# The last tile of a cross-attention and the first of a causal attention, interleaved

**Profiler page.** One profiled execution on the slowest core, in us unless ns is written; L12 is line 12 of the kernel. 1 busy time (PEld: TensorE's weight loads), 2 busy tenths in 40 slices (PEclk: granted clock), 3 DMA queues, 4 the chain that ended last, 5 costly groups with the idle time before them and its releaser, 6 DMA issues.

```text
span 1387.3 us, 30167 instructions
## 1 busy us (share of the span) xinstructions
PE 1242.2 (90%) x12514; PEld 834.5 (60%) x12514; DVE 821.8 (59%) x1817; ACT 657.2 (47%) x1110; POOL 165.0 (12%) x196
## 2 busy tenths in 40 slices
PE   5996997999999999999999999999977995449994
PEld 3674675555656666666666666666655663426663
DVE  2443885565467677767767776776754886302223
ACT  2331332333266666667666666766644552112221
POOL 0001321000010100101010010101002221221111
PEclk9998997899999999999999999999998998569998
DMA  7776000100190000000000000000004562021113
GB/s 296 276 292 204 1 1 0 48 0 0 51 252 26 26 26 16 11 26 25 26 26 26 13 14 26 26 26 1 1 17 119 202 205 83 23 69 46 43 39 110
DMA packets 46095, 94.31 MB, mean 68 GB/s; under 512 B 6834, under 2 KB 35890, under 8 KB 42644
## 3 DMA queue, kind: packets, MB, share of 16 engines
q1 hardware_dynamic: 42836, 86.68, 19.3%
q0 software_dynamic: 1872, 5.12, 1.0%
q10 hardware_dynamic: 1264, 0.72, 0.2%
HBM read 72.28 MB, written 20.23 MB: 67 GB/s over the span
## 4 chain that ended last, share of the span: by engine, by line
PE 66%; issue 17%; DVE 8%; ACT 3%; DMA 2%; POOL 2%; SPq 1%; POOLq 0%; DVEq 0%; ACTq 0%
PE psA L1831 10%; PE psS L1818 8%; PE psC L1845 7%; PE psD L1779 6%; PE psS L2105 6%; PE psD L1786 6%; PE psB L1831 4%; PE psB L1773 2%; PE psB L2123 2%; PE psC L2123 1%; PE psA L1533 1%; POOL moe_slots L636 1%; PE psS L1681 1%; DMA rel_scratch<-relbuf 1%; PE psB L1538 1%
## 5 line engine op out<-in xcount | busy, mean ns | idle before, releaser
L1221 DVE TENSOR_SCALAR_CACHE_REDUCE arena<-psS 128x1604 f32<-128x1604 f32 x128 | 234.0, 1828 | 160.4 <-PE psS L1818 160.3
L808 ACT ACTIVATE arena<-arena,least 128x1604 f32<-128x1604 f32 x128 | 209.0, 1633 | 29.2 <-DVE arena L1221 29.2
L1831 PEld LDWEIGHTS psA<-ident,arena 128*128 128x128 f32 x1024 | 114.6, 141 | 98.2 <-issue 68.6
L1831 PE MATMUL psA<-ident,arena 128*128 128x128 f32 x1024 | 162.6, 281 | 6.6 <-ACT arena L815 5.8
L815 ACT ACTIVATE arena<-psA 128x512 f32<-128x512 f32 x128 | 76.4, 597 | 108.5 <-PE psA L1831 108.5
L1818 PE MATMUL psS<-relbuf,region 32*128 32x400 f32 (+1 forms) x1024 | 122.2, 546 | 0.6 <-ACT relbuf L796 0.6
L1845 PE MATMUL psC<-arena 128*32 128x128 f32 (+1 forms) x3328 | 115.5, 275 | 1.0 <-DVE cT L1245 1.0
L1831 PE MATMUL psB<-ident,arena 128*128 128x128 f32 (+1 forms) x640 | 112.7, 274 | 0.0
L1779 PE MATMUL psD<-region,x_wk 128*32 128x401 f32 x984 | 105.5, 500 | 0.8 <-DVE arena L1215 0.7
L802 ACT ACTIVATE relbuf<-psD,x_k 128x401 f32<-128x401 f32 x120 | 71.4, 595 | 66.9 <-PE psD L1779 66.9
L1786 PE MATMUL psD<-x_wv,region 128*128 128x256 f32 (+1 forms) x390 | 101.5, 380 | 0.0
(11 more groups left out here) (359 smaller groups left out, 1973.9 us busy)
## 6 DMA issues: line engine op xcount, KB each, us to landing
arena<-in_ctx SPq DMA_DIRECT2D x8, 1664.0 KB, 6.9
arena<-in_ctxT SPq DMA_DIRECT2D x8, 1601.0 KB, 10.3
arena<-in_L_ffn_w SPq DMA_DIRECT2D x8, 1536.0 KB, 6.6
region<-in_ctxT SPq DMA_DIRECT2D x16, 600.0 KB, 4.1
moe_slots<-region SPq DMA_DIRECT2D x1, 9123.5 KB, 39.0
rel_scratch<-relbuf SPq DMA_DIRECT2D x18, 256.0 KB, 2.2
relbuf<-rel_scratch SPq DMA_DIRECT2D x64, 64.0 KB, 1.9
region<-in_ctxT SPq DMA_DIRECT2D x16, 200.5 KB, 2.5
```

The source lines that it names most:

```text
L808: act.activation(p4[p % 2], p4[p % 2], ACT.Exp, bias=least4[:, p % 2:p % 2 + 1], scale=-1.0, accum_out=total4[:, j, p:p + 1]).then_inc(sem ...
L1221: ts(p4[p % 2].rearrange("p (r k) -> p r k", r=QTR), psS[:, :].rearrange("p (r k) -> p r k", r=QTR)[:, :, 0:WQ], -1.0, None, ALU.mult, ALU ...
L1831: ins = pe.transpose((psA, psB)[g % 2][0:KEYS4[k], i_ * P:(i_ + 1) * P], p4[p % 2][:, k * P:k * P + KEYS4[k]], ident[:])
```

**Timings so far.**

| what | before |
|---|---|
| median of 3 runs | 1388.99 us (1388.01 to 1389.88) |
| the profiled execution | 1389.11 us, span 1387.3 us |
| TensorE matmul busy | 1242.2 us, 90% of the span |
| VectorE busy | 821.8 us, 59% |
| ScalarE busy | 657.2 us, 47% |
| GpSimd busy | 165.0 us, 12% |

**Computes.**

```
def _L0_xattn_ref(query, key, value, ...):
    q = einsum('bld,de->ble', query, Wq) + bq
    k = einsum('bld,de->ble', key, Wk) + bk
    v = einsum('bld,de->ble', value, Wv) + bv
    attn = softmax(einsum('bqe,bke->bqk', q, k), axis=-1)
    return einsum('bqk,bke->bqe', attn, v)

def _forward(x, ...):                       # the causal attention
    qs, ks = _heads(x @ wq_sem, sem_hd), _heads(x @ wk_sem, sem_hd)
    qg, kg = _rope(_heads(x @ wq_geo, geo_hd)), _rope(_heads(x @ wk_geo, geo_hd))
    v = _heads(x @ wv, v_hd)
    # null keys and value are put in front of ks, kg, v
    scores = qs . ks_full * sem_scale + qg . kg_full * geo_scale
    probs = softmax(where(mask, scores, NEG), axis=-1)
    return (probs . v_full) @ wo

x = x + _L0_xattn_ref(_layernorm(x), ctx_512, ctx_512, ...)
x = x + _L0_attn_ref(_layernorm(x), ...)
...                                         # four more blocks
```

**Patch.** The last tile of the cross-attention is taken out of `tile` and written out. The norm of causal tile 0 is computed by VectorE behind the answer of cross-attention tile 6, GpSimd's `rstd` for it comes ahead of `clear_values`, and TensorE turns it ahead of the last weighted sum. TensorE then issues the projections of causal tile 0 before it turns the last tile's answer (now through psD), and the values of tile 0 before it projects that answer. VectorE norms tile 1 before the rope of tile 0, and adds the last answer behind that rope. GpSimd's `clear_values` waits for the last scores and no longer for the last answer.

```diff
--- before.py
+++ after.py
@@ -537,7 +537,8 @@
             with pool.Fori(0, TILES) as t:
                 root(t + N1)
 
-            pool.wait_ge(sem("x1_done"), TILES)
+            root(N2)
+            pool.wait_ge(sem("x1_scores"), TILES)
             pool.wait_ge(sem("ld_const"), 7 * 16)
             clear_values(work2, 0)
 
@@ -547,9 +548,8 @@
                     ins = blockdiag(w["kbd"][:, 0, c], w["kT"][:, c, 0])
                 ins.then_inc(sem(pre + "_kbdG"), 1)
 
-            root(N2)
+            root(N2 + 1)
             key_blocks(work2, "a2", 0)
-            root(N2 + 1)
             for t in range(1, TILES):
                 if t + 1 < TILES:
                     root(t + (N2 + 1))
@@ -714,8 +714,13 @@
             with act.Fori(0, TILES // 2 - 1) as i:
                 for s in range(2):
                     tile(i, s, 2)
-            for s in range(2):
-                tile(TILES // 2 - 1, s, 1 - s)
+            tile(TILES // 2 - 1, 0, 1)
+            act.wait_ge(sem("ld_const"), 7 * 16)
+            act.activation(ident_r[:], ident[:], ACT.Copy)
+            act.activation(causal_r[:], causal[:], ACT.Copy).then_inc(sem("a2_mask"), 1)
+            copy_norm(N2, twice=True, ps=psD[:, D:2 * D])
+            act.wait_ge(sem("x1_oT_ps"), TILES)
+            act.activation(oT[:, 0, :], psD[:, 0:P], ACT.Copy).then_inc(sem("x1_oT"), 1)
 
 
             def attn_turned(w, pre, t, banks):
@@ -751,11 +756,7 @@
                 if t + 2 < TILES:
                     copy_norm(t + (N2 + 2), twice=True, ps=psD[:, D:2 * D])
 
-            act.wait_ge(sem("ld_const"), 7 * 16)
-            act.activation(ident_r[:], ident[:], ACT.Copy)
-            act.activation(causal_r[:], causal[:], ACT.Copy).then_inc(sem("a2_mask"), 1)
             act.wait_ge(sem("g_set"), 2)
-            copy_norm(N2, twice=True, ps=psD[:, D:2 * D])
             values(0, first=True)
             copy_norm(N2 + 1, twice=True, ps=psD[:, D:2 * D])
             for t in range(TILES):
@@ -1002,6 +1003,8 @@
                 ch.restart()
                 dve.wait_ge(sem("x1_o"), t + 1)
                 ts(onat[:, 0:P], psC[:, 0:P], rsum[:, s:s + 1], None, ALU.mult).then_inc(sem("x1_on"), 1)
+                if left == 1:
+                    norm(0, N2)
                 if left > 0:
                     turned(t + 1, 1)
                 dve.wait_ge(sem("x1_y"), t + 1)
@@ -1021,9 +1024,10 @@
             with dve.Fori(0, TILES // 2 - 1) as i:
                 for s in range(2):
                     tile(i, s, 2)
-            for s in range(2):
-                tile(TILES // 2 - 1, s, 1 - s)
-            dve.wait_ge(sem("x1_done"), TILES)
+            tile(TILES // 2 - 1, 0, 1)
+            ch(dve.reciprocal(rsum[:, 1:2], sums[:, 1:2]))
+            dve.wait_ge(sem("x1_o"), TILES)
+            ts(onat[:, 0:P], psC[:, 0:P], rsum[:, 1:2], None, ALU.mult).then_inc(sem("x1_on"), 1)
 
 
             def key_blocks(w, pre):
@@ -1091,10 +1095,11 @@
                 tt(onat[:].rearrange("p (h d) -> p h d", d=DH), vnx[:].rearrange("p (h d) -> p h d", d=DH),
                    bc(rsum[:, 0:H], 2, DH), ALU.mult).then_inc(sem("a2_on"), 1)
 
-            norm(0, N2)
-            queries_keys(0)
             dve.wait_ge(sem("xnT_ps"), N2 + 1)
             norm(1, N2 + 1)
+            queries_keys(0)
+            dve.wait_ge(sem("x1_y"), TILES)
+            tt(xt(TILES - 1), xt(TILES - 1), psC[:, D:2 * D], ALU.add).then_inc(sem("x1_done"), 1)
             for t in range(TILES):
                 tile(t)
             result(TILES - 1)
@@ -1580,12 +1585,8 @@
                                            ident[:])
                     ins.then_inc(sem("x1_pT"), 1)
 
-            def tile(i, s, left):
+            def weighted(i, s):
                 t = i * 2 + s
-                if left > 0:
-                    scores(*after(i, s, 1), t + 2 if left > 1 else None)
-                if left > 1:
-                    queries(t + 2)
                 pe.wait_ge(sem("x1_ptA"), t * 2 + 2)
                 pe.wait_ge(sem("x1_ptB"), t * 2 + 2)
                 pe.wait_ge(sem(f"ld_values1_{s}"), i * 16 + 16)
@@ -1594,6 +1595,14 @@
                         r = slice(j * LQ, (j + 1) * LQ)
                         ins = mm(psC[r, 0:DC], pt1[0:KEYS[k], k, r], c1[s][0:KEYS[k], j, k, :], start=k == 0, stop=k == KT - 1)
                 ins.then_inc(sem("x1_o"), 1)
+
+            def tile(i, s, left):
+                t = i * 2 + s
+                if left > 0:
+                    scores(*after(i, s, 1), t + 2 if left > 1 else None)
+                if left > 1:
+                    queries(t + 2)
+                weighted(i, s)
                 if left > 1:
                     width(t + 2)
                 pe.wait_ge(sem("x1_on"), t + 1)
@@ -1619,8 +1628,10 @@
             with pe.Fori(0, TILES // 2 - 1) as i:
                 for s in range(2):
                     tile(i, s, 2)
-            for s in range(2):
-                tile(TILES // 2 - 1, s, 1 - s)
+            tile(TILES // 2 - 1, 0, 1)
+            turn_norm(N2, psD[:, D:2 * D])
+            weighted(TILES // 2 - 1, 1)
+
 
 
             def values_of(ps, wv, k):
@@ -1708,13 +1719,17 @@
                     content(t + 1)
 
             pe.wait_ge(sem("ld_w2"), 8 * 16)
-            turn_norm(N2, psD[:, D:2 * D])
             projected(0)
+            pe.wait_ge(sem("x1_on"), TILES)
+            pe.transpose(psD[:, 0:P], onat[:, 0:P], ident[:]).then_inc(sem("x1_oT_ps"), 1)
             values_of(psS[:, 0:512], a2_wv, 0).then_inc(sem("a2_v"), 1)
+            pe.wait_ge(sem("x1_oT"), TILES)
+            mm(psC[:, D:2 * D], oT[:, 0, :], x1_wv, start=True, stop=True).then_inc(sem("x1_y"), 1)
             turn_norm(N2 + 1, psD[:, D:2 * D])
             pe.wait_ge(sem("a2_mask"), 1)
             mask(0)
             content(0)
+            pe.wait_ge(sem("x1_done"), TILES)
             for t in range(TILES):
                 tile(t)
             attn_turned_out("a2", TILES - 1, psD)
```

**Estimate beforehand.** The seam was taken as bound by a serial chain, not an engine's throughput. First scores 11.4 us sooner plus 1 to 2 us from the clock gave 1389.0 - 12.7 = 1376.3 us, between 1372.5 and 1380.5.

**After the run.** The kernel now needs 0.9% less time.

The kernel after took 1378.05 us (median of 5 runs, 1372.88 to 1379.79) beside 1389.70 us of the kernel before (5 runs, 1388.01 to 1390.06): ratio 0.991, 95% interval 0.9886 to 0.9933. In a second comparison, on another occasion, it took 1376.01 us beside 1391.47: ratio 0.9894 (0.9863 to 0.9926). So it is about 12 to 15 us faster.

The account below looks back on a forecast made before the run.

Parts of the forecast that it names:

- the answer's tail and two norms: Between the attentions: answer's tail and norm 0 stood from 111.1 to 118.26 us, norm 1 from 129.9 to 132.38; all leave the chain.
- first scores 11.4 us sooner: Causal attention's start: 111.3 + 3.9 + 2.8 + 3.0 = 121.0 us for the first scores instead of 132.38.
- the norm of causal tile 0 fits into the last softmax: Last cross-attention softmax: norm fits VectorE and ScalarE waits; its transposition costs TensorE some 0.5 us or less.
- should take about 3.9: Projections of causal tile 0: 3.78 and 2.23 us before, partly at low clock; about 3.9 us without it.
- Clock alone, the rival: Old order, idle stretches filled: gain mainly TensorE's clock, so most of 12 to 15 us, 1377 us or less; no chance given.
- may shrink towards half: First causal scores: they took 3.68 us and may shrink towards half as the low clock is met less.
- The 1 to 2 us put down for this: At the first scores: further gain from meeting the low clock less, 1 to 2 us more.
- The weights are no new wait: Ahead of the projections: last weight load issued at 99.7 us, landed 8.6 later, about 108.3, so no new wait.
- The gain reaches the end: Behind the first scores: every engine's order is the same, so the gain reaches the end, 1389.0 - 12.7 = 1376.3 us.
- The strongest way to end slower: Later matmuls, 989 us at 0.96 granted clock: a fall by 0.016 adds about 16 us, ending near 1392; slower with 0.03.

**Why the prediction was right, and where one step missed.**

The forecast was 1376.3 us, 12.7 less than before. Measured were 1378.05 in the first comparison (11.65 less) and 1376.01 in the second (15.5 less). Against the one profile of the kernel before, the two of the kernel after put the gain at 13.5 us at the seam and at 14.0 and 13.8 at the end of the span. That the forecast falls between the two differences of the medians is in part luck.

**The main cause is the shorter serial chain between the two attentions.** From the last maximum of the cross-attention to the first scores of the causal attention the kernel before took 31.11 us, the kernel after 19.43, twice: 11.68 us less. The forecast took the answer's tail and two norms off this chain and summed the projections, rope and key blocks that stay to first scores 11.4 us sooner. That the norm of causal tile 0 fits into the last softmax held: its transposition took TensorE 0.44 us, and the last weighted sum still started 6.67 us behind that maximum, 6.77 before. Three parts carry it, each shown by undoing it alone: the norm of causal tile 0 put back behind the last weighted sum delays the first scores by 5.87 us, the norm of tile 1 put back behind the rope by 2.47, the last answer's turn and projection put back ahead of the projections of tile 0 by 1.80; together 10.1 of the 11.68.

**How much of it is TensorE's clock.** With TensorE's idle stretches filled by idle transpositions the old order came to 28.19 us at full clock; the new order with the one wait ahead of its first scores filled came to 19.44. So at the full level on both sides order alone is worth 8.75 us, and 2.9 of the 11.68 are clock: mainly that the 32 projection matmuls no longer follow an idle TensorE and take 3.83 us instead of 5.81. That was in the forecast ("should take about 3.9"). Clock alone, the rival, took the old order only from 1390.14 to 1386.34 us.

**The step that missed** is the one on the first scores: that they "may shrink towards half" as the low clock is met less. They took 3.46 us against 3.68, since TensorE still waits about 3 us for the key blocks ahead of them; with that wait filled they took 1.94. The 1 to 2 us put down for this came from elsewhere: the second tile's scores fell from 3.29 to 1.94 us, and up to the norm of tile 3 the lead is 13.5 us. The amount was right by luck, its place was not. The filler did not help in the end: a low spell came 13 us later, and the time stayed (1375.91 beside 1376.01).

**The weights are no new wait**, as forecast: the projections start within 0.1 us of the last weighted sum's end. **The gain reaches the end**, as forecast: the lead is 14.6 us near 1028 us in the first profile of the kernel after and 14.5 in the second, and 14.0 and 13.8 at the end of the span. About 1 us of it was not forecast and arises in the first expert block; its cause is open. **The strongest way to end slower**, a denser start that costs granted clock later on, did not come: from 268 us to 1028 us the lead neither grew nor shrank (14.60 to 14.62 us in the first profile), and in the last 359 us the granted clock was 0.87 before and 0.87 and 0.86 in the two profiles after.

What stays open is the scatter of whole runs. The times of the kernel after lie between 1372.9 and 1379.8 us, those of the kernel before, over both later occasions, between 1384.3 and 1395.1. In the eight profiles taken, the stretch from near 1028 us to the end of the span took 358.4 to 364.2 us: 359.7 before, 360.3 and 360.4 after, the longest in the two kernels with fillers (364.2 and 362.9). There the profiles show TensorE's clock anywhere between 5 and 9 tenths, and it was not tried what sets it. That this is why the two comparisons put the gain at 11.7 and 15.5 us is likely and not shown, as the runs at the ends of the scatter were not profiled.

By the Trainium skill, page "TensorE: Matmul & The Clock Gate", section "The HAM clock gate (the "warmup" mystery)", the clock has two states, low after idleness and high after activity, and the monitor runs freely, not in step with the kernel. On the two states the traces agree: the granted clock of the kernel before is 0.50 at 118 to 122 us, behind 10 us in which TensorE was busy for 4.75; that of the kernel after is 1.00 over 108 to 118, where it was busy for 8.96. That the monitor runs freely no run here shows.

**What to carry to other kernels.**

At the seam of two stages, look for the work of the next stage that does not need the last tile: here the norm of tile 0 and its projections. Put that into the waits of the stage that ends, and let the last tile's tail run where the next chain is bound by another engine. Count idle TensorE time in front of its matmuls twice, once as the wait and once as the low clock behind it (here 5.81 us for 32 projection matmuls instead of 3.83), and judge a filler not by the instruction that it speeds but by the start of a tile two or three further on. Where whole runs scatter by more than the term in question, measure the distance between two fixed instructions in the traces.

**What the runs showed of the hardware.**

Undoing a single part cost more by tile 3 than at the first scores. With the norm of tile 1 put back behind the rope and key blocks the first scores came 2.47 us later and tile 3 4.8; with the last answer's turn and projection ahead of the projections of tile 0, 1.80 and 3.5; with the norm of tile 0 behind the last weighted sum, 5.87 and 8.9. Each time the low spell took in the next projections, 3.76 us for 16 matmuls instead of 2.03.

Filling a wait moved the low spell and did not remove it. In the old order with its idle stretches filled the first scores took 1.94 us instead of 3.68, and the second tile's 3.61 instead of 3.29. In the kernel after with one wait filled the first scores took 1.94 us instead of 3.46, and the second tile's 2.87 instead of 1.94.

VectorE's scaling of 128x256 took 0.61 us where GpSimd's memset ran beside it (105.01 to 105.56), against 0.42 for the same instruction at 112.75 with GpSimd idle, and in the later tiles 1.13 us beside GpSimd's key blocks:

```profile
130.44 3.00 POOL L524 TENSOR_TENSOR arena<-arena,headmask 128x512 f32<-128x512 f32 x2 [2.33 <-DVE arena L1052]
...
132.46 1.13 DVE L1067 TENSOR_SCALAR xn<-xs,mv,rstd 128x256 f32<-128x256 f32 x1
...
133.64 0.44 PE L1517 MATMUL psD<-ident,xn 128*128 128x128 f32 x2 [1.77 <-DVE xn L1067]
```

The Trainium skill, page "SBUF — State Buffer", section "SBUF: two separate sides", says that the port pair that GpSimd shares with VectorE's two-port modes is an exclusive lock held for the whole instruction. The rows fit: the scaling at 105.09 ended 0.14 us after the memset, and the one at 132.46 ended 0.15 us after GpSimd's second key block (133.44). Whether the scaling ran in such a mode no run here shows. At the seam it cost the chain nothing, as TensorE turned norm 0 only at 106.69. In the six later tiles each scaling took 1.13 us, and TensorE waited for it: 1.77 us in the row above, 4.5 us over the six. What another order there would give was not tried.
